# Scan stage: the gate matmuls of four periods issued in periods 0 and 2 instead of 2 and 3

### What is the reference?

```python
# state-space block: d_inner 256, d_state 16
deltaA = jnp.exp(delta[..., None] * A)
dBu = delta[..., None] * Bm[:, :, None, :] * u[..., None]
h = dA_t * h + dBu_t                  # step over 512 positions
y_t = jnp.einsum('bdn,bn->bd', h, C_t)
...
y = (ys + u * D) * silu(res)
# experts: 32 of them, hidden 64, and a shared one
for e in range(E):
    u = xf @ expert_gate_w[e]; y, g = jnp.split(u, 2, axis=-1)
    out = out + combine[:, e:e + 1] * (silu(g) * y @ expert_down_w[e])
out = shared + out
```

### What does the change do?

The gate matmuls that TensorE issues in each four periods stay four, in the same order. Before, two were issued in period 2 and two in period 3, in both cases after the spread of B and ahead of the state sums. Now two are issued in period 0 and two in period 2, which have neither spread nor sums. In a batch's last period one gate is issued, for the 17th unit; before, that period had three. Which silu a gate waits for isn't changed, and no other engine's program is.

```diff
             if n % 2 == 1:
                 spread_b(n + 1)
-            if n % 4 == 2:
-                gate(x + 2)
-                gate(x + 3)
-            if n % 4 == 3:
-                gate(x + 3)
+            if n % 2 == 0:
                 gate(x + 4)
-                if i == N - 1:
-                    gate(x + 5)
+                gate(x + 5)
+            if i == N - 1:
+                gate(x + 5)
             if n % 2 == 1:
                 sums((n - 3) // 2)
```

### Where does the old version spend its time?

The page is one execution under the profiler, slowest core; times in us unless marked ns, Lnnn a source line. Parts: engine busy times, 40 slices in busy tenths (PEclk is TensorE's granted clock), DMA queues, the critical chain, the costliest instruction groups (busy, mean ns, idle before and its releaser), DMA issues. The chain is left out here.

```text
span 657.4 us, 7948 instructions
## 1 busy us (share of the span) xinstructions
PE 567.5 (86%) x2712; PEld 246.4 (37%) x2712; DVE 485.3 (74%) x747; ACT 328.4 (50%) x485; POOL 293.9 (45%) x249
## 2 busy tenths in 40 slices
PE   3998069999999999999999764799999999999985
PEld 2532023332333233333333222355655555555442
DVE  6383638999899989998999578256677676766731
ACT  2537468563656576666661110311265655555563
POOL 2000027997889889897989750065500000000000
PEclk9997568998999999999999977799999999999999
DMA  8122753345424352524221114122201110111000
GB/s 279 58 69 82 246 203 112 129 144 160 132 93 161 127 171 84 190 102 156 82 96 49 37 47 150 42 97 98 97 28 48 34 59 26 50 43 49 3 18 17
DMA packets 42921, 63.59 MB, mean 97 GB/s; under 512 B 4857, under 2 KB 20129, under 8 KB 42497
## 3 DMA queue, kind: packets, MB, share of 16 engines
q1 hardware_dynamic: 42720, 62.98, 29.0%
q0 software_dynamic: 160, 0.10, 0.1%
HBM read 50.94 MB, written 11.93 MB: 96 GB/s over the span
## 5 line engine op out<-in xcount | busy, mean ns | idle before, releaser
L771 POOL TENSOR_TENSOR hC<-h,c_rep 128x1024 f32<-128x1024 f32 x64 | 150.9, 2358 | 100.8 <-DVE h L754 99.4
L754 DVE TENSOR_TENSOR_SCAN h<-dA,bank 128x1024 f32<-128x1024 f32 x64 | 146.3, 2286 | 2.1
L1443 DVE TENSOR_REDUCE rowmax<-bank 128x1 f32<-128x384 f32 (+3 forms) x176 | 107.6, 637 | 43.9 <-PE bank L1090 43.8
L672 ACT ACTIVATE dA<-delta_rep,A 128x512 f32<-128x512 f32 (+1 forms) x128 | 81.7, 710 | 27.5 <-DVE h L754 27.3
L1303 ACT ACTIVATE probs<-bank 128x896 f32<-128x896 f32 x64 | 58.7, 917 | 64.8 <-PE bank L1135 64.4
L777 POOL TENSOR_TENSOR weighted<-hidden,w_rep 128x512 f32<-128x512 f32 x64 | 81.2, 1270 | 20.5 <-PE bank L611 19.6
L979 POOL COPY v_aug<-v_all 128x32 f32<-128x32 f32 x64 | 10.5, 209 | 157.4 <-PE bank L1153 157.4
L746 DVE TENSOR_TENSOR bank<-du_rep,bank 128x1024 f32<-128x1024 f32 x64 | 78.2, 1223 | 2.0 <-issue 2.0
L682 ACT ACTIVATE silu_g<-bank 128x512 f32<-128x512 f32 x68 | 39.9, 597 | 78.6 <-PE bank L589 78.2
L598 PE MATMUL bank<-xnP,gate_v 128*128 128x512 f32 x128 | 69.2, 622 | 6.3 <-DVE hidden L734 5.8
L611 PE MATMUL bank<-weighted,down 128*128 128x512 f32 x128 | 68.7, 619 | 0.0
(11 more groups left out here) (182 smaller groups left out, 769.5 us busy)
## 6 DMA issues: line engine op xcount, KB each, us to landing
w_rep<-comb_dram SPq DMA_DIRECT2D x64, 256.0 KB, 3.2
delta_rep<-delta_dram SPq DMA_DIRECT2D x32, 256.0 KB, 3.8
du_rep<-du_dram SPq DMA_DIRECT2D x32, 256.0 KB, 3.4
c_rep<-c_dram SPq DMA_DIRECT2D x16, 256.0 KB, 3.3
q_rows<-q_stack SPq DMA_DIRECT2D x16, 192.0 KB, 2.6
k_rows<-k_stack SPq DMA_DIRECT2D x16, 192.0 KB, 3.0
delta_dram<-delta SPq DMA_DIRECT2D x3, 512.0 KB, 6.7
du_dram<-du SPq DMA_DIRECT2D x3, 512.0 KB, 7.4
```

The source lines that it names most:

```text
L672: ins = nc.scalar.activation(dA[:, n % A_SLOTS, g, g:], delta_rep[:, r % REP_SLOTS, g, g:], ACT.Exp, scale=scale)
L754: nc.vector.tensor_tensor_scan(row(h[:, n % 2]), row(dA[:, n % A_SLOTS]), row(bank[:, DBU:DBU + 2, :]), 0.0, ALU.mult, ALU.add).then_inc(s ...
L771: nc.gpsimd.tensor_tensor(hC[:, n % C_SLOTS], h[:, n % 2], c_rep[:, q, :].unsqueeze(1).to_broadcast([P, 2, SEQ]), ALU.mult).then_inc(hC_do ...
L1443: nc.vector.reduce_max(rowmax[:, i, heads[0]:heads[-1] + 1], src, AX_X).then_inc(max_done, 1)
```

### How long did it take before?

| | |
|---|---|
| device time, median of 3 (range) | 655.42 us (654.9 to 658.17) |
| the profiled execution: time, span | 659.24 us, 657.4 us |
| granted TensorE clock, mean of the profiled execution | 0.946 |
| busy share: TensorE, VectorE, ScalarE, GpSimd | 86%, 74%, 50%, 45% |
| scan stage in the trace | from about 92 to 370 us |
| VectorE: scan, product with B, hidden product, mean of one | 2286, 1223, 668 ns |
| GpSimd: state times C, weighted hidden, mean of one | 2358, 1270 ns |
| ScalarE: one decay half, one silu, mean of one | 710, 597 ns |

### What was expected?

VectorE was taken to set the scan stage's pace, idling 12.9 us only for TensorE's value matmul. 655.4 - 12.9 + 1.9 (output-copy places and slower start) = 644.4 us, range 641 to 651.

### Faster or slower?

The kernel now needs 1.3% more time.

| | before | after |
|---|---|---|
| device time, median | 655.16 us (4 runs) | 663.59 us (662.96 to 665.13, 4 runs) |
| ratio, 95% interval | | 1.0128 (1.0085 to 1.017) |
| profiled execution: time, span | 659.24, 657.4 us | 663.15, 661.2 us |
| first scan to last scan starts, in the trace | 91.1 to 364.9: 273.8 us | 89.8 to 369.2: 279.4 us |
| end of the trace, counted from the last scan's start | 292.5 us | 292.0 us |

The kernel is 1.3% slower; 644.4 us was forecast. Between these two traces the scan stage takes 5.6 us more; ahead of it and behind it the trace of after is 1.8 us shorter. The profiled execution of before is one of its longer ones: it holds the wait of 3.41 us at 167, where the same wait later takes 1.81. Without those 1.6 us the stage before takes 272.2 us, and the loss in it is 7.2 us.

The account below looks back on a forecast made before the run.

Parts of the forecast that it names:

- the gain: Scan stage: VectorE's idle before the hidden product, waiting for TensorE's value matmul, 12.9 us in all, expected to go almost wholly.
- the price: Period 2: gates newly need silus of the same period; 1.9 us left for three output-copy places and a slower start.
- VectorE sets the pace and idles only for the value matmul: Scan stage: a period lasts 2.29 + 1.22 + 0.67 = 4.18 us; VectorE idles only before the hidden product, 12.9 us.
- The 12.9 us go almost wholly: TensorE: period 3 falls from six or seven units (5.2 to 6.0 us) to at most 5 (4.3 us), ending value's lateness.
- The gates of period 2 wait 3.8 us after the scan's end for their silus: Period 2: silus follow decays released by scan 1 and a table load, the first at about 208.15.
- the slack of 0.5 to 0.8 us: After the waiting gates: value ends 7.6 us against 8.36, spread 8.5 against 9.0, next value 11.9 against 12.5.
- 1.9 us set aside for the exceptions: Three places where a batch's output copy (about 0.6 us) precedes the silus, and a slower start: 1.9 us added.
- A matmul takes 0.86 to 0.94 us: TensorE, in order: a 128x512 f32 matmul takes two passes, 0.86 to 0.94 us of its time.
- the value matmul of period 3 ends 11.9 us after the scan, against a deadline of 12.5: Next value behind the spread, which ends at 8.5 and is due at 9.0: predicted in time.
- The strongest way to slower: TensorE's new idle, about 2 us per four periods, lowers its clock: 20.8 us more, to 665 us; slower given 0.04.

### Why was the prediction wrong?

The forecast was 644.4 us; 663.59 us was measured, 1.3% slower than before. A period is the stretch from one scan of VectorE to the next, about 4 us, 16 to a batch; ScalarE makes its silus in the last two of each four periods, and TensorE issues gates, down and value matmuls in a fixed order. **Main cause:** in the kernel after, the gates of period 2 stand ahead of a value matmul and wait there for silus that ScalarE makes only in that same period, after decays released by the last scan and a table load. That wait reaches VectorE, which sets the pace of the scan. With the value matmul issued ahead of the two gates of every even period, and nothing else changed, the kernel took 654.55 us. With the table loads taken away (Exp in place of Silu), so that the awaited results came 1.28 us earlier, it took 648.3 us, where the same edit in the kernel before left 653.79 us. In the terms of the forecast, the gain was put at 12.9 us and came to 6.6 in the traces, and the price was put at 1.9 us and came to 13.8.

Step by step, as the prediction put it:

- *VectorE sets the pace and idles only for the value matmul.* Right: in both traces a period is 4.04 us wherever nothing is late, and the difference is the sum of such delays. (Its instructions overlap a little: 4.04 us, not the 4.18 that their durations add up to, so that every deadline counted with 4.18 was 0.14 us too late for each period.) In the kernel after it also waits 1.8 us for the spread of B.
- *The 12.9 us go almost wholly.* Half right. At each of the three boundaries between batches the wait of 1.81 us went, and what it added to the period fell from 1.92 to 0.10 us, 5.5 us in all. The waits behind periods 3 with a skip matmul only shrank, from 0.54 and 0.71 us to 0.42: the queue of TensorE there now starts later, behind the awaited silu. And 1.6 of the 12.9 us belong to a drop of the clock in the profiled execution, which took 659.24 us; the other boundaries don't have it, and the median of before, 655.16 us, probably doesn't (later executions of before with the same mean clock, 0.946 to 0.947, took 657.7 us and more).
- *The gates of period 2 wait 3.8 us after the scan's end for their silus, and the slack of 0.5 to 0.8 us holds.* The wait was found and timed rightly (the first silu was done at about 210.25, 3.8 us after the end of the scan that released the decays ahead of it). **The step that failed is the slack: it was worked out for an ordinary period and taken for all, with 1.9 us set aside for the exceptions.** It failed in three places, at 13.8 us in all:
  1. In a batch's last period the first hidden product comes ahead of the scan, so that its value is due 2.29 us earlier. It was late by 1.37 us, which made the period 1.3 us longer, three times: 3.9 us. The order is in the text of the kernel before; the forecast had no deadline for this period.
  2. After a batch's start ScalarE's output copy comes ahead of the silus. The forecast counted its 0.6 us, but the copy also waits for the shared expert's down matmul, which the gates in period 0 had pushed back: 1.30 us more. ScalarE waits for TensorE, and then TensorE for ScalarE. That cost 2.0 us a batch, 6.1 us in all. Neither half of the change does it alone: with only the second pair moved, from period 3 to 2, these periods lost 0.57 us, with only the first moved, from 2 to 0, 0.17 us.
  3. At the start of the stage eight decay halves stand in a row, so the first awaited silu was done at about 105.5, four microseconds after TensorE was ready for the gates. Meanwhile the granted clock went to 0.50, and the gates took 3.8 us instead of 2.0. The start cost 3.8 us net, not the part of 1.9 us that I had left for it. With the old places in the first four periods alone the kernel took 658.6 us, 1.9 above the kernel before on the same chip, where the whole change had cost 8.4.
- *A matmul takes 0.86 to 0.94 us, and the value matmul of period 3 ends 11.9 us after the scan, against a deadline of 12.5.* Too short around spread, skip and sums: from 213.91 to 217.97 the trace has four steps of 0.96 to 1.05 us. The value was ready 12.6 us after the scan and was due at 12.2, which makes the 0.42 us. (The two passes that the forecast gives an f32 matmul are two records in the trace.)
- *The strongest way to slower: idle time lowers the clock.* A lower clock does cost time (1.6 us at one boundary of the kernel before), but it isn't the cause here. In the steady part of the traced execution the clock stayed at 1.00, with waits of up to 1.73 us in every second group; it fell only in the wait of 4.1 us at the start. The mean clock of the four executions, 0.947 to 0.956, is that of the kernel before, 0.946 to 0.956 in most. The price that counts was the wait itself.

Sum of the trace: -5.5 at the boundaries, -1.1 behind the skip matmuls, +3.9, +6.1 and +3.8 in the three places: 7.2 us, of a measured difference of 8.4 us in the medians. The last microsecond isn't located. Also open: with only the first pair moved to period 0 the kernel took 660.38 us, 4.9 more than before, though the one execution traced has a scan stage as long as the old one. Its four longest executions had a lower mean clock (0.939 to 0.944, not 0.949), the others were longer than before as well, and where they lost wasn't seen. And the gain was oversized by itself: even with value ahead of the gates, where the new wait costs next to nothing, the kernel stands only 0.9 us below before, which its interval doesn't tell from no change.

The Trainium skill, TensorE: Matmul & The Clock Gate, section Part 3: Packing small matmuls, says of traces of packed matmuls that matmuls start and end in strict program order, with no reordering, though the engine can pull weight loads ahead. The trace agrees, also for these: with the gates waiting from 208.7 to 210.28, the down matmul behind them, whose input GpSimd had finished at 206.0, didn't go ahead of them; it ran at 212.10.

### What carries over to other kernels?

When a matmul is moved earlier in an in-order queue, what it may wait for moves too: list, for its new place, every awaited result and when it comes, and for everything queued behind it the deadline in each kind of period, the first and the last of a batch and the start of the stage above all. If the awaited result comes late in the period, issue first what the pacing engine needs and then the waiting one; here that order alone was worth 9 us (663.59 against 654.55). And look for loops: a copy on the other engine that waits for work which the move delays, ahead of the result that the move awaits.

### What did the runs show of the hardware?

- Here a table load costs ScalarE 1.28 us and nothing beside it: a copy starts at 207.75 (0.56 us), the load runs from 208.33 to 209.61, and the next silu starts at 209.63. The Trainium skill, ScalarE: Activation LUTs, section What ACT_TABLE_LOAD costs, gives about 1283 ns, which agrees, and about 1380 ns more for a drain, which doesn't show here; the measurement decides. Timeline of the kernel after:

```profile
207.75 0.56 ACT L683 COPY u<-bank 128x512 f32<-128x512 f32 x1
...
208.33 1.28 ACT L679 ACT_TABLE_LOAD   x1
...
209.63 1.08 ACT L679 ACTIVATE silu_g<-bank 128x512 f32<-128x512 f32 x2
```

- Between f32 matmuls of 128 rows and 128 columns one of them, two records, takes 0.86 us at the full clock (it starts at 212.10, the next at 212.96); around matmuls of another shape (16 rows for the spread, 32 columns for the sums) the steps are 0.95 to 1.05 us. The Trainium skill, TensorEngine Tiling (Array Packing), section Key Properties, says that changing the tiling mode drains TensorE; that would agree, but no run here separates it from the semaphore waits at the same places. Timeline of the kernel after:

```profile
212.10 1.02 PE L611 MATMUL bank<-weighted,down 128*128 128x512 f32 x2
...
212.96 1.02 PE L598 MATMUL bank<-xnP,gate_v 128*128 128x512 f32 x2
...
213.91 1.12 PE L579 MATMUL bank<-low,sel_b 16*128 16x512 f32 x2
...
214.96 1.13 PE L620 MATMUL bank<-u,skip_diag 128*128 128x512 f32 x2
...
216.01 1.06 PE L624 MATMUL bank<-hC,sel_sum 128*32 128x512 f32 x8
```
